# Thirteen small tables looked up by one-hot products instead of gathers, and a reordered tail, in an eight-core recommendation tower

**Trace summary.** How to read it: one execution, slowest core, us unless ns; L and a number is a source line. 1 busy time by engine, 2 the same in 40 slices (tenths; PEclk the granted TensorE clock), 3 DMA queues, 4 the chain that set the end, 5 groups by cost and what they waited for, 6 DMA issues and landing times.

```text
span 98.8 us, 1079 instructions; the slowest of 8 cores (97.0 to 98.8 us)
## 1 busy us (share of the span) xinstructions
PE 65.9 (67%) x398; PEld 27.1 (27%) x399; DVE 46.4 (47%) x75; ACT 27.1 (27%) x55; POOL 44.7 (45%) x43
## 2 busy tenths in 40 slices
PE   0000000000059999999998899999999999967992
PEld 0000000000023347323212121222235244636980
DVE  0005523551414143384669886649877279011030
ACT  5000010010101013584595748400420101053131
POOL 0477777777777800380000029999999000000000
PEclk9999999999999999999999999999999999999999
DMA  1799991000000003500000000000000000000000
GB/s 19 84 272 213 238 265 26 7 7 7 7 7 7 7 3 95 64 0 0 10 0 0 0 0 0 0 0 0 0 0 7 0 0 0 0 3 0 7 0 0
DMA packets 5703, 3.34 MB, mean 34 GB/s; under 512 B 3425, under 2 KB 5234, under 8 KB 5698
## 3 DMA queue, kind: packets, MB, share of 16 engines
q1 hardware_dynamic: 4928, 3.08, 14.3%
q0 software_dynamic: 768, 0.20, 2.0%
q10 hardware_dynamic: 2, 0.00, 0.0%
HBM read 3.08 MB, written 0.20 MB: 33 GB/s over the span
## 4 chain that ended last, share of the span: by engine, by line
PE 52%; issue 18%; DVE 13%; DMA 9%; POOL 3%; ACT 3%; DVEq 0%
PE x_ps L411 20%; DMA embedded<-in_tbl,ids_sb 6%; PE x_ps L366 5%; PE spread_ps L376 4%; POOL embedded L268 3%; PE spread_ps L357 3%; PE x_ps L445 3%; DVE embedded_parts L586 3%; DVE products L609 3%; PE x_ps L347 3%; DVE embedded_parts L584 3%; DMA ids_sb<-in_ids 3%; PE spread_ps L335 2%; DVE embedded_parts L580 2%; DVE embedded_rest L582 2%
## 5 line engine op out<-in xcount | busy, mean ns | idle before, releaser
L325 PE MATMUL x_ps<-select_tile,ident_bf 128*128 128x512 bf16 x34 | 10.7, 476 | 28.4 <-DMA embedded<-in_tbl,ids_sb 28.3
L268 POOL DMA_INDIRECT embedded<-in_tbl,ids_sb x24 | 23.8, 991 | 10.3 <-issue 7.0
L609 DVE TENSOR_TENSOR products<-spread_ps,x_twice 128x1024 f32<-128x1024 f32 x20 | 23.6, 1220 | 8.1 <-PE spread_ps L376 8.0
L411 PE MATMUL x_ps<-products,w_sb 128*64 128x512 f32 x80 | 20.2, 608 | 0.6 <-DVE products L609 0.6
L291 POOL TENSOR_TENSOR pool_products<-pool_spread,x_twice 128x1024 f32<-128x1024 f32 x4 | 9.4, 2358 | 14.6 <-ACT pool_spread L663 14.6
L325 PEld LDWEIGHTS x_ps<-select_tile,ident_bf 128*128 128x128 bf16 x35 | 4.0, 117 | 34.0 <-issue 31.9
L580 DVE CAST embedded_parts<-embedded 128x64 bf16<-128x64 f32 x6 | 2.0, 338 | 16.2 <-DMA embedded<-in_tbl,ids_sb 16.2
L600 DVE TENSOR_TENSOR squares<-squares,spread_ps 112x1024 f32<-112x1024 f32 (+2 forms) x6 | 7.3, 1220 | 4.5 <-PE spread_ps L357 3.1
L663 ACT ACTIVATE embedded_df<-embedded 128x64 f32<-128x64 f32 x6 | 2.2, 360 | 23.7 <-DMA embedded<-in_tbl,ids_sb 23.7
L281 POOL TENSOR_TENSOR block_x<-grouped_x,mask 128x1536 f32<-128x1536 f32 x2 | 5.7, 2834 | 6.4 <-DMA grouped_x<-x_groups 6.4
L663 ACT ACTIVATE squares<-x_ps 112x512 f32<-112x512 f32 (+2 forms) x12 | 6.5, 592 | 4.0 <-PE x_ps L347 4.0
(11 more groups left out here) (73 smaller groups left out, 71.2 us busy)
## 6 DMA issues: line engine op xcount, KB each, us to landing
top_sb<-in_top SPq DMA_DIRECT2D x1, 512.0 KB
w_sb<-in_w SPq DMA_DIRECT2D x5, 96.0 KB
select_f_sb<-in_select_f SPq DMA_DIRECT2D x1, 448.0 KB
embedded<-in_tbl,ids_sb POOLq DMA_INDIRECT x24
w_sb<-in_w SPq DMA_DIRECT2D x1, 384.0 KB
top_z<-in_top SPq DMA_DIRECT2D x1, 256.0 KB
select_g_sb<-in_select_g SPq DMA_DIRECT2D x1, 192.0 KB
x_groups<-embedded_df SPq DMA_DIRECT2D x1, 192.0 KB
```

The lines of the kernel that those rows point to most:

```text
L268: nc.gpsimd.indirect_dma_start(out=embedded[:, f, :], out_offset=None, in_=tables[f], in_offset=bass.IndirectOffsetOnAxis(ap=ids_sb[:, f:f ...
L325: nc.tensor.matmul(x1_ps[:, 0], ident_bf16[:, 0], select_tile[:].rearrange("p f h -> p (f h)")[:, 0:BANK], start=True, stop=True)
L411: mm = nc.tensor.matmul(x2_ps[u * HIDDEN:(u + 1) * HIDDEN, c, :], w1_sb[:, t % 2, t // 2, :], of_q[:, a, :], start=(q == order[0] and a == ...
L609: nc.vector.tensor_tensor(products[:, n % RING], slot_of(c, q, u), x1_twice[:, c, u].unsqueeze(1).broadcast_to([P, 2, BANK]), ALU.mult).th ...
```

**Old kernel.**

| | before |
|---|---|
| time, median of 3 | 99.94 us (99.84 to 99.98) |
| the profiled execution's own time | 100.71 us |
| its span, first to last instruction | 98.8 us (cores 97.0 to 98.8) |
| busy: PE, DVE, POOL, ACT | 65.9, 46.4, 44.7, 27.1 us |
| chain that ended last | PE 52%, issue 18%, DVE 13%, DMA 9%, POOL 3%, ACT 3% |
| gather issues (L268, POOL), 24 | 23.8 us busy, mean 991 ns; 7.0 us idle in issue |
| warming products (L325, PE), 34 | 10.7 us busy; 28.3 us idle before them, on gathers |
| granted TensorE clock | 1.0 on every core |

**Task.**

```python
e = jnp.stack([tbl_0[ids[:, 0]], ..., tbl_23[ids[:, 23]]], axis=1)      # (1024, 24, 16)
Xk = e
for W in (W0, W1, W2):                                                   # 64 outputs each
    Wr = W.reshape(24, Xk.shape[1], 64)
    Xk = jnp.einsum('bfd,bhd,fho->bod', e, Xk, Wr)
    outs.append(Xk.sum(axis=2))
z = jnp.concatenate(outs, axis=1)                                        # z1, z2, z3
h = jnp.concatenate([z, dense_ctx], axis=1)                              # 192 + 16
h = jnp.maximum(h @ W_top1 + b_top1, 0.0)
h = jnp.maximum(h @ W_top2 + b_top2, 0.0)
y = h @ W_top3
```

**Modification.** Thirteen tables are no longer gathered. All ids are sent to 125 partitions, and each small table is loaded whole, 8 or 10 rows to a partition. VectorE makes a one-hot matrix per feature (which partition holds the sample's row), TensorE multiplies it with the table, and VectorE masks the 8 or 10 candidate rows with the id's remainder and sums them. The splits work on pairs of quads; the casts of the selection matrices go from VectorE to ScalarE; 8 warming products start when the ids are there, and 12 follow the look-ups. In the tail the last x2 copy is divided between ScalarE and VectorE, z3 is summed in two column halves of TensorE, whose upper and lower half of rows enter the MLP by a doubled weight, z2 is copied after the operands of the z3 sum, and the z1 products of the MLP stand before the group transposes and before the z3 sum.

```diff
...
-WARM_UP = 28
+SMALL_ROWS = P - 3
+SMALL_BANKS = ((8, (1, 2, 3)), (8, (10, 13, 16, 23)), (10, (4, 6, 17)), (10, (9, 15, 21)))
+SMALL_RUNS = (((1, 3, 1),), ((10, 3, 3), (23, 1, 1)), ((4, 2, 2), (17, 1, 1)), ((9, 3, 6),))
+SMALL = tuple(f for _, features in SMALL_BANKS for f in features)
+LARGE = tuple(f for f in range(FEATURES) if f not in SMALL)
+LARGE_OF = tuple(tuple(f for f in LARGE if f // QUAD == i) for i in range(QUADS))
+SMALL_MAX = 10
+MASK_STEPS = 6
+TO_INTEGER = 1.5 * 2 ** 23
+WARM_UP = 12
...
         z3_banks = [x1_ps[:, 0], x2_ps[:, 0]]
-        mlp1_banks = [spread_ps[:, 0, 0], spread_ps[:, 0, 1], x1_ps[:, 0], spread_ps[:, 1, 0]]
-        mlp2_banks = [spread_ps[:, 1, 1], x2_ps[:, 1]]
-        y_bank = x1_ps[:, 1]
+        mlp1_banks = [x1_ps[:, 0], x1_ps[:, 1], spread_ps[:, 0, 0], spread_ps[:, 0, 1]]
+        mlp2_banks = [spread_ps[:, 1, 0], spread_ps[:, 1, 1]]
+        y_bank = x2_ps[:, 1]
...
+        def wait_embedded(engine, i):
+
+            engine.wait_ge(gathered[i], 16 * len(LARGE_OF[i]))
+            banks = [n for n, (_, features) in enumerate(SMALL_BANKS) if any(f // QUAD == i for f in features)]
+            engine.wait_ge(small_selected, sum(len(runs) for runs in SMALL_RUNS[:max(banks) + 1]))
...
+            return z3_halves[:, columns], z3_banks[c][:, 0:PAIR_B]
+
+        def x2_rows(u):
+
+            rows = slice(u * HIDDEN, (u + 1) * HIDDEN)
+            return (x2[rows, 1].rearrange("p b d -> p d b"),
+                    x2_ps[rows, 1, :].rearrange("p (d b) -> p d b", d=DIM))
...
             sp.dma_start(ids_sb[:], ids).then_inc(ids_loaded, 16)
+            sp.dma_start(ids_all.rearrange("p b f -> p (b f)"),
+                         ids.rearrange("b f -> (b f)").unsqueeze(0).broadcast_to([SMALL_ROWS, SAMPLES * FEATURES])
+                         ).then_inc(ids_all_loaded, 16)
+            for n, (rows, features) in enumerate(SMALL_BANKS):
+                for k, f in enumerate(features):
+                    sp.dma_start(small_tables[n][:, k, :], tables[f].rearrange("(p t) d -> p (t d)", t=rows)
+                                 ).then_inc(small_loaded, 16)
             sp.dma_start(ident[:], identity).then_inc(select_loaded, 16)
             sp.dma_start(select_f_sb[:], select_f).then_inc(select_loaded, 16)
             sp.dma_start(select_g_sb[:], select_g).then_inc(select_loaded, 16)
...
         def _(pool):
+            for n, rows in enumerate((8, 10)):
+                nc.gpsimd.iota(part_ends[:, n], [[rows - 1, 2]], base=0, channel_multiplier=rows,
+                               allow_small_or_imprecise_dtypes=True).then_inc(ramps_made, 1)
+            nc.gpsimd.iota(row_in_part[:], [[1, SMALL_MAX]], base=0, channel_multiplier=0,
+                           allow_small_or_imprecise_dtypes=True).then_inc(ramps_made, 1)
+            nc.gpsimd.memset(warm[:], 1.0).then_inc(warm_ready, 1)
             pool.wait_ge(ids_loaded, 16)
-            for f in range(FEATURES):
+            for f in LARGE:
                 nc.gpsimd.indirect_dma_start(
                     out=embedded[:, f, :], out_offset=None, in_=tables[f],
                     in_offset=bass.IndirectOffsetOnAxis(ap=ids_sb[:, f:f + 1], axis=0),
-                ).then_inc(gathered[f // 2], 16)
+                ).then_inc(gathered[f // QUAD], 16)
...
+            def look_up(n):
+
+                rows, features = SMALL_BANKS[n]
+                pe.wait_ge(one_hot_made, sum(len(runs) for runs in SMALL_RUNS[:n + 1]))
+                for k in range(len(features)):
+                    mm = nc.tensor.matmul(small_banks[n][:, k * rows * DIM:(k + 1) * rows * DIM], one_hot[n][:, k, :],
+                                          small_tables[n][:, k, :], start=True, stop=True)
+                mm.then_inc(small_made, 1)
 
             def transpose_parts():
 
-                pe.wait_ge(pads_cleared, 1)
-                pe.wait_ge(parts_made, QUADS)
+                pe.wait_ge(pads_cleared, 2)
+                pe.wait_ge(parts_made, QUAD_PAIRS)
...
-                for k in range(HALF_F):
-                    mm = nc.tensor.matmul(z3_banks[c][HIDDEN:P, 0:PAIR_B], w2_sb[:, k, :],
-                                          inter[:, k, c * PAIR_B:(c + 1) * PAIR_B],
-                                          start=(k == 0), stop=(k == HALF_F - 1))
+                for k in range(HALF_F // 2):
+                    for half in range(2):
+                        of = half * HALF_F // 2 + k
+                        mm = nc.tensor.matmul(z3_banks[c][half * HIDDEN:(half + 1) * HIDDEN, 0:PAIR_B], w2_sb[:, of, :],
+                                              inter[:, of, c * PAIR_B:(c + 1) * PAIR_B],
+                                              start=(k == 0), stop=(k == HALF_F // 2 - 1))
                 mm.then_inc(z3_made, 1)
 
+            def mlp1_z1(m):
+                nc.tensor.matmul(mlp1_banks[m][:, 0:SAMPLES], top1_z1_dense[:, m * P:(m + 1) * P], z1_dense[:],
+                                 start=True, stop=False)
+
+            pe.wait_ge(warm_ready, 1)
+            pe.wait_ge(ids_all_loaded, 16)
+            keep_warm(8, spread_ps[:, 0, 0])
+            pe.wait_ge(small_loaded, 16 * len(SMALL))
+            for n in range(len(SMALL_BANKS)):
+                look_up(n)
+            keep_warm(WARM_UP, spread_ps[:, 0, 0])
...
+            pe.wait_ge(z1_reduced, PAIRS * D_STEPS)
+            pe.wait_ge(z3_copied[0], 1)
+            mlp1_z1(0)
+            mlp1_z1(1)
             transpose_groups(1, 0)
             transpose_groups(1, 1)
             pe.wait_ge(block_ready, 3)
             interact(2, range(CHUNK_G))
             interact(3, range(CHUNK_G // 2))
             interact(4, range(CHUNK_G // 2, CHUNK_G))
-            pe.wait_ge(z3_copied[0], 1)
+            mlp1_z1(2)
+            mlp1_z1(3)
             sum_z3(1)
-
-            pe.wait_ge(z1_reduced, PAIRS * D_STEPS)
+            pe.wait_ge(z2_copied, len(INTERACTIONS) - 1)
+            pe.wait_ge(z2_copied_by_dve, 1)
             for m in range(M1):
-                nc.tensor.matmul(mlp1_banks[m][:, 0:SAMPLES], top1_z1_dense[:, m * P:(m + 1) * P], z1_dense[:],
-                                 start=True, stop=False)
+                nc.tensor.matmul(mlp1_banks[m][:, 0:SAMPLES], top1_z2[:, m * P:(m + 1) * P], z2[:],
+                                 start=False, stop=False)
             pe.wait_ge(z3_copied[1], 1)
             for m in range(M1):
-                nc.tensor.matmul(mlp1_banks[m][:, 0:SAMPLES], top1_z23[:, m * P:(m + 1) * P], z23[:],
+                nc.tensor.matmul(mlp1_banks[m][:, 0:SAMPLES], top1_z3[:, m * P:(m + 1) * P], z3_halves[:],
                                  start=False, stop=True).then_inc(mlp1_made, 1)
...
+            def mask_parts():
+
+                dve.wait_ge(ramps_made, 3)
+                dve.wait_ge(ids_loaded, 16)
+                for n, rows in enumerate((8, 10)):
+                    nc.vector.tensor_scalar(ids_mod[:, n], ids_sb[:], 1.0 / rows, (1.0 - rows) / (2.0 * rows),
+                                            ALU.mult, ALU.add).then_inc(small_step, 1)
+                dve.wait_ge(small_step, 2)
+                nc.vector.tensor_scalar(ids_mod[:], ids_mod[:], TO_INTEGER, None, ALU.add).then_inc(small_step, 1)
+                dve.wait_ge(small_step, 3)
+                for n, rows in enumerate((8, 10)):
+                    nc.vector.tensor_scalar(ids_mod[:, n], ids_mod[:, n], TO_INTEGER, -float(rows),
+                                            ALU.subtract, ALU.mult).then_inc(small_step, 1)
+                dve.wait_ge(small_step, 5)
+                nc.vector.tensor_tensor(ids_mod[:], ids_mod[:], ids_sb[:].unsqueeze(1).broadcast_to([P, 2, FEATURES]),
+                                        ALU.add).then_inc(small_step, 1)
+                dve.wait_ge(small_step, MASK_STEPS)
+                for n, (rows, features) in enumerate(SMALL_BANKS):
+                    k = 0
+                    for first, count, stride in SMALL_RUNS[n]:
+                        of = ids_mod[:, n // 2, first:first + (count - 1) * stride + 1:stride]
+                        nc.vector.tensor_tensor(
+                            part_masks[n][:, k:k + count], of.unsqueeze(2).broadcast_to([P, count, rows]),
+                            row_in_part[:, 0:rows].unsqueeze(1).broadcast_to([P, count, rows]), ALU.is_equal)
+                        k += count
+
+            def ids_of(first, count, stride):
+                return ids_all[:, :, first:first + (count - 1) * stride + 1:stride].rearrange("p b f -> p f b")
+
+            def make_one_hot(n):
+
+                rows, features = SMALL_BANKS[n]
+                done = MASK_STEPS + sum(len(runs) for runs in SMALL_RUNS[:n + 1])
+                k = 0
+                for first, count, stride in SMALL_RUNS[n]:
+                    first_row, last_row = (part_ends[0:SMALL_ROWS, n // 2, e:e + 1] for e in range(2))
```

(172 more changed lines are left out.)

5 lines of the change are left out of this document (1 added, 4 removed).

**After the run.** Slower: a run takes 7.7% more time than it did.

The changed kernel is slower: 107.64 us (107.3 to 108.42) against 99.96 us for the kernel before, ratio 1.077 (1.072 to 1.082). The profiled execution took 107.3 us, its longest core 105.5 us; the granted TensorE clock was 0.92 to 0.97 on the cores where it had been 1.0.

The account below looks back on a forecast made before the run. The first 37 us were taken as bound by one chain, GpSimd's 24 gathers and VectorE's splits. Start -8.9, cold TensorE +1.5, tail -1.2: 99.94 us becomes 91.3 us, range 88.3 to 94.6.

Parts of the forecast that it names:

- The gathers are issued by 18 us and land in time.: Kernel start: the 11 remaining gathers finish issuing near 18 us and should land just in time for their splits.
- The loads run at the 242 GB/s of the kernel before.: Kernel start: 1.54 MB of ids and 0.93 MB of tables take some 10 us at the earlier loaded stretch's rate.
- w0 there at 16 us, selection 4.5 us, three splits of 2.1 us, so parts at 28.5 us.: VectorE's work before the transposes: selects, then splits three pairs, so the parts are ready 8.9 us earlier than before.
- TensorE may be cold, 1.5 us.: Before the transposes: some 6 us without work after the last warming product may slow TensorE; 1.5 us charged.
- The tail (x2 copy on two engines, z3 sum in halves) gives 1.2 us.: Kernel end: divided x2 copy, z3 sum in side-by-side halves and z2 copies off the chain save about 1.2 us.
- the products of the MLP's first layer behind it: Tail, after the z3 sum: the first MLP layer has as many products there as before.
- the middle of the layer-2 work: Between the start and the tail: claimed to be the same work as before, with no term in the sum.
- The strongest way to end slower: Kernel start: longer loads starve the gathers and the broadcast runs slow; parts after 40 us, time 102 us; slower 0.04.

**Why the prediction of 91.3 us was wrong.**

The main cause of the slowdown is how the new loads lie over the DMA engines. Ids and tables were loaded to 125 partitions, and about five packets were under way at a time (4.8 and 5.1 on average). With the broadcast of the ids on 128 partitions and nothing else changed, the kernel took 102.09 us instead of 107.64. With the tables loaded as 112 and 13 partitions too, the 13 issued by ScalarE, it took 99.31 us, which is 0.55% faster than the kernel before. So 8.3 us came from the way the loads are laid out, more than the whole slowdown of 7.7 us. The Trainium skill, "DMA: Bandwidth & Descriptors", section "Why a DMA increments its semaphore by 16 and not by 1", says that a DMA runs on the largest number of engines, up to 16, that divides the slowest dimension both of its source and of its destination. That is 5 for 125 and 16 for 128 and for 112; by that rule the trace agrees, with 4.8 packets at once for the ids on 125 partitions and 14.5 on 128. The tables went from 5.1 packets at once on 125 partitions to 8.0 on 112: above five, as the rule allows, though an average below 16.

The prediction missed by 16.3 us (107.64 against 91.3). The layout of the loads was 8.3 of them. The other 8.0 remain with both loads spread; 5.9 of them are the transposes, which began at 34.4 us instead of 28.5, 1.2 are the tail, which was to give that much and gave nothing, and some 0.5 the clock, charged with 1.5 us where it cost 2.0.

Point by point, on the slowest core of each kernel ("both loads spread": ids on 128 partitions, tables as 112 and 13; w0 are the weights of the first interaction layer, which VectorE adds up ahead of the selection):

| | predicted | changed kernel | both loads spread |
|---|---|---|---|
| ids there | 9 us | 16.4 | 11.7 |
| first look-up | 13 | 25.7 | 17.1 |
| w0 added | 16 | 29.7 | 21.3 |
| transposes begin | 28.5 | 42.7 | 34.4 |

- *The gathers are issued by 18 us and land in time.* Right: the last issue ended at 16.1 us, and no split waited for a gather in the changed kernel.
- *The loads run at the 242 GB/s of the kernel before.* This step failed, and it was the one that turned the sign. That rate had been measured on other loads, none of them to 125 partitions. While the new ones ran, the core moved 136 and 94 GB/s. They also stopped SyncE: one issue stood for 10.4 us, so that w0, behind them in the same queue, was issued at 22.9 us. With the ids on 128 partitions the longest issue was 3.1 us and w0 was issued at 17.5 us, with both loads spread at 12.0. Even on 128 partitions the ids did not reach the assumed rate on the slowest core: 1.57 MB in 8.4 us is 187 GB/s.
- *w0 there at 16 us, selection 4.5 us, three splits of 2.1 us, so parts at 28.5 us.* These terms add up to 26.8 us; the other 1.7 us have no term. The splits took 2.1 us each; the selection took 6.2 us (30.0 to 36.25 us). The making of the one-hot matrices, between the ids and the selection, was in no term of the sum. It took 9.7 us on VectorE. In the changed kernel it was over at 26.1 us, before w0 came; with both loads spread it lies on the path, and w0 was added right behind it at 21.3 us, against 16 forecast. With VectorE reading the ids in one stretch instead of every 24th word (both loads spread, 46 warming products) the stage took 4.75 us, but the time stayed at 97.3 against 97.05 us, as w0 then came last.
- *TensorE may be cold, 1.5 us.* Right in kind, a little small: the 16 transposing products took 4.04 instead of 2.13 us at a granted clock of 0.50 (the level of 1.2 GHz). With 52 instead of 12 warming products ahead of them the changed kernel took 105.79 us, 1.85 us less; with both loads spread, 46 instead of 12 took it from 99.31 to 97.05 us, 2.3 us less.
- *The tail (x2 copy on two engines, z3 sum in halves) gives 1.2 us.* It gives nothing: 10.50 us from the start of the last x2 copy to the end, against 10.51. A copy of 64 partitions by 512 elements took as long as two of 128 by 256 in sequence, and the transposes, which had begun after the first half, now wait for the whole: 0.5 us lost. The z3 sum gained 0.66 (1.58 to 0.92 us), and the products of the MLP's first layer behind it, forecast as equal, took 0.18 more (2.17 against 1.99 us). The tail's edits alone, on the kernel before, took 99.28 us, 0.57 us less than it; nearly all of that gain is the first z3 sum's, in the middle of the layer-2 work (1.22 to 0.70 us in the chain), which the prediction had called unchanged.
- *The strongest way to end slower* had named gathers that starve behind the loads and a broadcast far below 242 GB/s, with parts after 40 us and a time of 102 us. The broadcast was slow and the parts came at 42.6 us, but the gathers did not starve, and no reason had been given for the slow broadcast. Slower was given a chance of 4%.

The sum for the slowest cores, changed kernel against the kernel before: parts 5.2 us later, 2.0 us more until the first spread product (4.77 against 2.74 us from the first transpose), 0.7 us back in the middle, nothing in the tail: 6.5 of the 6.7 us by which the longest span grew. In place of 28.5 us for the parts, the best measured variant, both loads spread with TensorE kept warm, began the transposes between 32.3 and 34.1 us by core, and took 97.05 us.

**What to carry to other kernels.**

The rate of a load depended here on the number of partitions it went to. Before a rate is taken from another load, compare that number: 125 against 128 was worth 5.55 us. The slow loads also held back what was issued behind them on the same queue (w0 issued at 22.9 us instead of 12.0 with both loads spread), so count a load for every later consumer. When gathers are replaced, the new work of VectorE between arrival and use is a term of the sum, and engines that fall idle ahead of their next stage need a price too.

**What the runs showed of the hardware.**

- Loads to 125 partitions had about 5 packets under way, the ids to 128 partitions 14.5 (11.6 when the tables were spread too). With more at once each 12,288-byte packet took longer (953 against 503 ns), so the ids' own rate rose less than threefold: 1.54 MB in 13.0 us, 118 GB/s, became 1.57 MB in 8.4 us, 187 GB/s. With all else that was under way, the core moved 136 and 258 GB/s in the stretches measured.
- VectorE read one id in every 24 words at 3.1 ns an element in the operation with two scalars (1.224 us for 384 elements, 0.432 for 128) and 2.5 ns in the compare (1.112 and 0.466 us). In one stretch 384 elements took 0.48 and 0.56 us. The Trainium skill, "Vector Engine (DVE) Microarchitecture Reference", section "5.2 Measured stream behaviour on trn2", gives 2.50 to 2.51 ns a column where both sources, or the destination alone, step by 24 words. The compare here, with one source stepping, took the same 2.5 ns; the two-scalar operation was slower.
- A copy's time went with its elements per partition: 64 by 512 took 1.02 us, on ScalarE and on VectorE, and two of 128 by 256 took 1.03 us together.
- The granted clock in the profile did not show every slow stretch. In the changed kernel the first 8 warming products took 3.51 us, 0.44 each, with the granted clock at 1.00 throughout; 12 of the same shape later took 2.75 us, 0.23 each.
